# Units of the neighbour counts set between other products in the first stage of a graph, linear-attention and expert layer

### What is the reference?

```python
xn = layernorm(x)
# graph part: mean over the incoming edges, three layers, all four states joined
m = concat([h[dst], h[src] - h[dst]]) @ W + b
h = relu(segment_sum(m, dst) / max(count, 1))
gnn = concat([xn, h1, h2, h3]) @ Wf + bf
# attention part: 8 heads of 32 channels
q, k, v = split((xn @ w_qkv + b_qkv).reshape(N, 8, 96), 3)
k, v = layernorm(k) * kln_g + kln_b, layernorm(v) * vln_g + vln_b
ret = q @ (k.T @ v / N) + xn
mix = gelu(ret @ w1 + b1) @ w2 + b2 + xn
x = x + gnn + mix
# then a layer of 8 experts, two chosen for each node, which the change does not touch
x = x + experts(layernorm(x))
```

### What was edited?

The one-hot sums are cut into single units (`unit`). In the loop of keys and values a unit now stands behind each few matmuls of `keys_values` and `moments`; in the hidden products and in the first products two units stand behind every half or tile, and ScalarE copies them in the same order. Two batches are built and summed ahead of the loop, and the two behind the first products are gone. The edge keys are made before the last chunks of `xn` are split, their transposes go ahead of the first `keys_values`, and the ten transposes of `xn` use eight banks in place of four. The attention's bias rows are loaded and prepared first of all. The weights' lower halves are made by GpSimd in place of VectorE, from a copy scaled by ScalarE in place, and GpSimd's differences of the graph weights wait until the keys are made. In the folding chain the identity is added to `mT` by two matmuls and ScalarE copies the sum out; the batches beside it stand in another order. The diff, cut:

```diff
-        X_BANK = (2, 3, 0, 1)
+        X_BANK = (4, 5, 6, 7, 2, 3, 0, 1, 2, 3)
 
         NKV = NT // 2
-        HOT_FOLD = 2 * NKV
+        HOT_FOLD = 2 * NKV + 2
         HOT_H1 = HOT_FOLD + 3
         HOT_G = HOT_H1 + NC
-        HOT_LAST = HOT_G + NT // 2
         NHOT = NG // BG
-        assert HOT_LAST <= NHOT
-        assert SETS * HOT_H1 < 3 * UC and SETS * HOT_G <= 4 * UC
+        assert HOT_G + NT // 2 == NHOT
+        assert SETS * (HOT_FOLD + 2) <= 3 * UC and SETS * HOT_G <= 4 * UC
...
@@ -407,13 +406,13 @@
 
         @block.gpsimd
         def _(pool):
+            pool.memset(bkv[0:33, :], 0.0)
+            pool.memset(bout[0:34, :], 0.0).then_inc(S("bias0"), 1)
...
-            pool.memset(bkv[0:33, :], 0.0)
-            pool.memset(bout[0:34, :], 0.0)
...
-            pool.wait_ge(S("wqkv_in"), 16)
-            for k in range(KD):
-                ins = pool.tensor_copy(heads(wq[:, k], 0), wqkv[:, k].rearrange("p (h s c) -> p h s c", s=3, c=HC)[:, :, 0, :])
-            ins.then_inc(S("wq"), 1)
-            pool.wait_ge(S("w_in"), 128)
-            for l in range(3):
-                pool.tensor_tensor(stg[:, l, 0:2], stg[:, l, 0:2], stg[:, l, 2:4], ALU.subtract).then_inc(S("wd"), 1)
             pool.wait_ge(S("xt"), 2 * NC)
             pool.memset(kv_n[:, :, :, D + P:D + P + 1].rearrange("p u t o -> p (u t) o"), 1.0)
             pool.memset(kv_n[:, :, :, D + 2 * P + 1:D + 2 * P + 2].rearrange("p u t o -> p (u t) o"), 1.0).then_inc(S("kv_ones"), 1)
+            pool.wait_ge(S("w_in"), 128)
+            pool.wait_ge(S("keys"), 1)
+            for l in range(3):
+                pool.tensor_tensor(stg[:, l, 0:2], stg[:, l, 0:2], stg[:, l, 2:4], ALU.subtract).then_inc(S("wd"), 1)
+            for i, (hi, lo, raw) in enumerate(HALF_LIST):
+                pool.wait_ge(S("w_hi"), i + 1)
+                pool.tensor_tensor(lo, raw, hi, ALU.subtract).then_inc(S("w_lo"), 1)
...
+            v.wait_ge(S("bkv_in"), 2 * 16)
+            step(v.tensor_reduce(bsum[0:33], bkv[0:33].rearrange("p (s c) -> p s c", c=HC), AX_X, ALU.add))
+            v.scalar_tensor_tensor(bias_kv[0:33].rearrange("p (s c) -> p s c", c=HC), bsum[0:33].rearrange("p (s o) -> p s o", o=1).to_broadcast([33, 16, HC]),
+                                   -1.0 / HC, bkv[0:33].rearrange("p (s c) -> p s c", c=HC), ALU.mult, ALU.add).then_inc(S("bias"), 1)
...
+            v.wait_ge(S("bias_hi"), 2)
+            v.scalar_tensor_tensor(brow[32:33, :], bias_kv[32:33, :], WS, brow[32:33, :], ALU.mult, ALU.subtract)
+            v.scalar_tensor_tensor(bout16[32:34, :], bout[32:34, :], WS, bout16[32:34, :], ALU.mult, ALU.subtract)
...
-            v.wait_ge(S("bias_in"), 16 * BIAS_DMAS)
-            step(v.tensor_reduce(bsum[0:33], bkv[0:33].rearrange("p (s c) -> p s c", c=HC), AX_X, ALU.add))
-            v.scalar_tensor_tensor(bias_kv[0:33].rearrange("p (s c) -> p s c", c=HC), bsum[0:33].rearrange("p (s o) -> p s o", o=1).to_broadcast([33, 16, HC]),
-                                   -1.0 / HC, bkv[0:33].rearrange("p (s c) -> p s c", c=HC), ALU.mult, ALU.add).then_inc(S("bias"), 1)
...
-            for i in range(4):
-                x_low(i)
-            v.wait_ge(S("wkv_hi"), 1)
-            v.scalar_tensor_tensor(wkv_lo, wkvc, WS, wkv_hi, ALU.mult, ALU.subtract)
-            v.wait_ge(S("bias_hi"), 2)
-            v.scalar_tensor_tensor(brow[32:33, :], bias_kv[32:33, :], WS, brow[32:33, :], ALU.mult, ALU.subtract)
-            v.scalar_tensor_tensor(bout16[32:34, :], bout[32:34, :], WS, bout16[32:34, :], ALU.mult, ALU.subtract).then_inc(S("wkv_lo"), 1)
-            for i in range(4, 8):
+            for i in range(6):
                 x_low(i)
             v.wait_ge(S("win_in"), 2 * 16 * NC)
             v.tensor_scalar(ki, win_s, 31 * P, None, ALU.bitwise_and)
             step(v.tensor_tensor(ka, win_d, gbase.rearrange("p (c o) -> p c o", o=1).to_broadcast([P, NC, WIN]), ALU.subtract))
             v.scalar_tensor_tensor(kc, ka, 32.0 * P, ki, ALU.mult, ALU.add)
             v.tensor_tensor(klo, win_s, ki, ALU.subtract).then_inc(S("keys"), 1)
+            for i in range(6, 8):
+                x_low(i)
+            v.wait_ge(S("wkv_hi"), 1)
+            v.scalar_tensor_tensor(wkv_lo, wkvc, WS, wkv_hi, ALU.mult, ALU.subtract).then_inc(S("wkv_lo"), 1)
             for i in range(8, 2 * NC):
                 x_low(i)
...
-            def weight_low(i):
-                hi, lo, raw = HALF_LIST[i]
-                v.wait_ge(S("w_hi"), i + 1)
-                v.scalar_tensor_tensor(lo, raw, WS, hi, ALU.mult, ALU.subtract).then_inc(S("w_lo"), 1)
-
             v.wait_ge(S("keycols"), 1)
+            hot(0)
+            hot(1)
             variances(0)
-            hot(0)
+            hot(2)
             for j in range(NKV):
                 normalise(j)
-                hot(2 * j + 1)
+                hot(2 * j + 3)
                 if j + 1 < NKV:
                     variances(j + 1)
-                weight_low(j)
-                if j + 1 < NKV:
-                    hot(2 * j + 2)
-            weight_low(NKV)
-
-            hot(HOT_FOLD)
+                    hot(2 * j + 4)
+
+            v.wait_ge(S("bias_in"), 16 * BIAS_DMAS)
+            v.wait_ge(S("wqT_in"), 1)
...
-            hot(HOT_FOLD + 1)
-
-            v.wait_ge(S("mT"), 1)
-            for G in range(KD):
-                v.tensor_copy(retb[:, G:G + 1], ps[:, 2 + G, D:D + 1])
-                ins = v.tensor_copy(mT[:, G, :], ps[:, 2 + G, 0:D + 1])
-            step(ins)
-            for G in range(KD):
-                ins = v.tensor_tensor(mT[:, G, G * P:(G + 1) * P], mT[:, G, G * P:(G + 1) * P], ident, ALU.add)
-            ins.then_inc(S("mT_in"), 1)
-            hot(HOT_FOLD + 2)
+            for b in range(HOT_FOLD, HOT_H1):
+                hot(b)
...
-            for b in range(HOT_LAST, NHOT):
-                hot(b)
...
+            a.wait_ge(S("bias0"), 1)
+            bq4 = I["L0_mix_b_qkv"].rearrange("(o h s c) -> o s h c", o=1, s=3, c=HC)
+            for r in (0, 32):
+                a.dma_start(bkv[r:r + 1, :].rearrange("p (s h c) -> p s h c", s=2, c=HC), bq4[:, 1:3]).then_inc(S("bkv_in"), 16)
...
+            for i, n in enumerate(("vln_g", "vln_b")):
+                a.dma_start(gbkv[:, i], I[f"L0_mix_{n}"].partition_broadcast(P)).then_inc(S("bias_in"), 16)
+            a.wait_ge(S("bias"), 1)
+            a.activation(brow[0:33, :], bias_kv[0:33, :], ACT.Copy, scale=WS).then_inc(S("bias_hi"), 1)
+            a.wait_ge(S("bias_in"), 16 * BIAS_DMAS)
+            a.activation(bout16[0:34, :], bout[0:34, :], ACT.Copy, scale=WS).then_inc(S("bias_hi"), 1)
...
+            a.wait_ge(S("wqkv_in"), 16)
+            for k in range(KD):
+                ins = a.activation(heads(wq[:, k], 0), wqkv[:, k].rearrange("p (h s c) -> p h s c", s=3, c=HC)[:, :, 0, :], ACT.Copy)
+            ins.then_inc(S("wq"), 1)
...
-                a.activation(ht_hi[:, k, c * 512:(c + 1) * 512], ps[:, X_BANK[i % 4], :], ACT.Copy).then_inc(S("xt_hi"), 1)
-
-            x_high(0)
-            x_high(1)
+                a.activation(ht_hi[:, k, c * 512:(c + 1) * 512], ps[:, X_BANK[i], :], ACT.Copy).then_inc(S("xt_hi"), 1)
+
+            for i in range(4):
+                x_high(i)
             a.wait_ge(S("wkvc"), 1)
             a.activation(wkv_hi, wkvc, ACT.Copy, scale=WS).then_inc(S("wkv_hi"), 1)
-            for i in range(2, 6):
+            for i in range(4, 2 * NC):
                 x_high(i)
...
-            for i in range(6, 2 * NC):
-                x_high(i)
-            a.wait_ge(S("wqT"), 1)
-            a.activation(cols, ps[:, 6, 3 * P:4 * P], ACT.Copy)
-            a.activation(wqT[:, :, D], ps[:, 6, 3 * P + 104:3 * P + 104 + KD], ACT.Copy)
-            a.activation(wqT[:, :, 0:D], ps[:, 7, :].rearrange("p (g d) -> p g d", g=KD), ACT.Copy).then_inc(S("wqT_in"), 1)
...
-                a.activation(hi, raw, ACT.Copy, scale=WS).then_inc(S("w_hi"), 1)
-
-            def counts(b):
-
...
+                a.activation(raw, raw, ACT.Copy, scale=WS).then_inc(S("w_ws"), 1)
+                a.wait_ge(S("w_ws"), i + 1)
+                a.activation(hi, raw, ACT.Copy).then_inc(S("w_hi"), 1)
+
...
+            kv_square(0)
+            a.wait_ge(S("wqT"), 1)
+            a.activation(cols, ps[:, 5, 0:P], ACT.Copy)
+            a.activation(wqT[:, :, D], ps[:, 5, 104:104 + KD], ACT.Copy)
+            a.activation(wqT[:, :, 0:D], ps[:, 4, :].rearrange("p (g d) -> p g d", g=KD), ACT.Copy).then_inc(S("wqT_in"), 1)
             kv_root(0)
+            a.wait_ge(S("wkv_lo"), 1)
             a.wait_ge(S("w_in"), 128)
-            weight_high(0)
-            a.wait_ge(S("wkv_lo"), 1)
+            counts(0)
+            counts(1)
             for j in range(NKV):
-                counts(2 * j)
                 if j + 1 < NKV:
                     kv_square(j + 1)
-                counts(2 * j + 1)
+                counts(2 * j + 2)
+                for t in (2 * j, 2 * j + 1):
```

(216 more changed lines are left out.)

3 lines of the change are left out of this document (removed).

### What does the profiler show before the change?

One profiled execution on the slowest core, in us unless ns is written; L12 is line 12 of the kernel. 1 busy time (PEld: TensorE's weight loads), 2 busy tenths in 40 slices (PEclk: granted clock), 3 DMA queues, 4 the chain that ended last, 5 costly groups with the idle time before them and its releaser, 6 DMA issues. The chain is left out here.

```text
span 975.2 us, 19347 instructions
## 1 busy us (share of the span) xinstructions
PE 817.8 (84%) x6513; PEld 537.8 (55%) x6514; DVE 559.4 (57%) x1054; ACT 363.5 (37%) x828; POOL 171.6 (18%) x173
## 2 busy tenths in 40 slices
PE   0689966897899999999999998553999999999920
PEld 0545543454344444444444446552899999999910
DVE  6888975555282152221521258687577777777707
ACT  0567747433011021010210231850556556556510
POOL 6200000000011000011000011101244444444310
PEclk9799959998999999999999999555999999999975
DMA  9000000000000000000001343901011111111118
GB/s 294 13 1 1 2 1 1 1 2 1 0 1 0 1 0 1 0 0 1 0 1 43 135 166 132 321 1 65 29 43 52 45 43 48 48 43 51 35 49 286
DMA packets 33200, 47.68 MB, mean 49 GB/s; under 512 B 3692, under 2 KB 27752, under 8 KB 33032
## 3 DMA queue, kind: packets, MB, share of 16 engines
q1 hardware_dynamic: 27776, 34.82, 10.6%
q0 software_dynamic: 4544, 12.20, 3.9%
q10 hardware_dynamic: 840, 0.13, 0.1%
HBM read 36.18 MB, written 10.95 MB: 48 GB/s over the span
## 5 line engine op out<-in xcount | busy, mean ns | idle before, releaser
L1219 PE MATMUL ps<-mem 128*128 128x128 f16 (+3 forms) x1376 | 330.6, 266 | 12.8 <-DVE mem L950 4.4
L1220 PE MATMUL ps<-mem 128*128 128x128 f16 (+3 forms) x1376 | 332.1, 265 | 0.0
L1221 PE MATMUL ps<-mem 128*128 128x128 f16 (+3 forms) x1376 | 331.5, 265 | 0.0
L1412 PE MATMUL ps<-mem 128*128 (+2 forms) x1200 | 257.3, 376 | 1.9 <-issue 1.9
L1412 PEld LDWEIGHTS ps<-mem 128*128 128x128 f16 x1200 | 117.8, 98 | 139.0 <-issue 4.8
L1219 PEld LDWEIGHTS ps<-mem 128*128 128x128 f16 (+1 forms) x1376 | 135.3, 98 | 54.7 <-issue 11.8
L1221 PEld LDWEIGHTS ps<-mem 128*128 128x128 f16 (+1 forms) x1376 | 135.7, 99 | 32.5 <-issue 1.1
L1220 PEld LDWEIGHTS ps<-mem 128*128 128x128 f16 (+1 forms) x1376 | 135.4, 98 | 31.6 <-issue 0.7
L1199 ACT ACTIVATE mem<-ps,mem 128x128 f32<-128x128 f32 x352 | 95.8, 383 | 109.3 <-PE ps L1221 109.3
L476 POOL TENSOR_TENSOR mem<-mem 128x512 f32<-128x512 f32 (+1 forms) x30 | 37.7, 1277 | 512.2 <-ACT mem L1150 286.2
L789 DVE TENSOR_TENSOR mem<-ps,mem 128x512 f32 (+2 forms) x30 | 19.0, 674 | 189.5 <-PE ps L1412 188.8
(11 more groups left out here) (260 smaller groups left out, 798.6 us busy)
## 6 DMA issues: line engine op xcount, KB each, us to landing
mem<-L_ffn_W SPq DMA_DIRECT2D x16, 1024.0 KB, 7.6
mem<-yrows SPq DMA_DIRECT2D x8, 512.0 KB, 7.3
xrows<-mem SPq DMA_DIRECT2D x5, 512.0 KB, 8.8
out<-mem SPq DMA_DIRECT2D x4, 512.0 KB
mem<-x SPq DMA_DIRECT2D x2, 768.0 KB, 4.9
mem<-L_gnn_W SPq DMA_DIRECT2D x3, 512.0 KB, 9.5
mem<-L_gnn_Wf SPq DMA_DIRECT2D x4, 256.0 KB, 9.6
mem<-L_ffn_b SPq DMA_DIRECT2D x1, 1024.0 KB, 4.8
```

Source lines behind the costliest of these rows:

```text
L1219: pe.matmul(out_, w_hi, x_hi, start=first, stop=False)
L1220: pe.matmul(out_, w_hi, x_lo, start=False, stop=False)
L1221: return pe.matmul(out_, w_lo, x_hi, start=False, stop=last)
L1412: ins = pe.matmul(ps[:, bass.ds(2 * (c % 2) + f, 1), 0:n], g_[:, s_, f * P:(f + 1) * P], at[:, bass.ds(c * NT + s_, 1), 0:n], start=s_ == ...
```

### How fast was the old version?

| what | value |
|---|---|
| time, median of 3 runs | 977.66 us |
| time of the profiled execution | 976.79 us |
| its span | 975.2 us |
| PE busy | 817.8 us (84%) |
| DVE busy | 559.4 us (57%) |
| ACT busy | 363.5 us (37%) |
| POOL busy | 171.6 us (18%) |
| first graph layer's products begin at | 241.23 us |

### What happened to the run time?

Faster: a run takes 0.52% less time than it did.

The changed kernel takes 970.93 us (median of 8 runs, 969.13 to 975.13), the kernel before 975.87 us beside it (8 runs): a ratio of 0.9948 with a 95% interval of 0.9923 to 0.9972, so some 5 us are gained of the 27 us that were forecast. The profiled execution took 969.13 us with a span of 967.7 us, and the first graph layer's products begin at 234.93 us in place of 241.23. From there to the end both spans need nearly the same, 734.0 us before (975.2 - 241.23) and 732.8 us after.

What follows compares the result with a forecast made beforehand. No single engine was taken to bound the front part: TensorE waits in turn for ScalarE's copies and VectorE's tables. 15 + 5 + 4 + 4 + 3 - 4 = 27 us takes 977.66 to about 951 us, range 942 to 962.

Steps and rivals of the forecast that it cites:

- 15 of the 21.0 us as won: Front part: units placed between other products hide ScalarE's copies, winning 15 of TensorE's 21.0 us of waits for them.
- and 5 of the 7.7: Front part: two batches ready ahead of the loop win 5 of TensorE's 7.7 us of waits for one-hot tables.
- "about 4 us" before the loop: Before the loop: tables start some 8 us sooner, of which about 4 us remain after the two batches put there.
- "4 us" of costs: Set against the gains: 4 us for waiting on bias loads at the start and GpSimd's eleven subtractions slowing VectorE.
- "4 us" at the end: End of the front part: the two batches behind the first products leave, winning 4 us.
- "3 us" in the folding: Folding: it no longer waits for weight halves, winning 3 us.
- the way to a slower kernel: Late bias loads (some 15 us), GpSimd's fourteen subtractions (about 1 us each), longer ScalarE work: near 983 us; slower, chance 0.02.

### Why was the prediction wrong?

**The main cause.** The change cut the batches of counts into units and so took the wait for ScalarE away, but VectorE's order kept making each table just before its batch was once needed, and the first units are now needed half a batch earlier. In the hidden products and the first products TensorE then waited for VectorE instead: there its waits for ScalarE's copies went from 12.3 to 1.5 us, and its waits for tables from none to 14.7 us. With the tables made one batch earlier there, and nothing else changed, the kernel took 954.03 us in place of 970.93, and in the whole front part the waits for tables fell to 0.9 us. A gain of 27 us was forecast and about 5 us were measured, so this order is worth 16.9 of the 22 us that were missing (14.8 us in the two profiled executions, whose front parts end at 234.93 and 220.11 us). Most of the rest lies in the folding, which was forecast 3 us shorter and came out 3 us longer.

**Step by step.**

- "15 of the 21.0 us as won" from ScalarE's copies, "because ScalarE stays the tighter engine in the hidden products": the step that failed. 11.4 us of that wait did go, 10.8 us of it in the hidden and the first products, but there 14.7 us of waits for tables came in its place: VectorE, and not ScalarE, was the engine that came last, and ScalarE stood idle 1.12 us in a chunk. A chunk of hidden products went from 5.01 to 5.81 us, and a pair of tiles of the first products only from 5.89 to 5.76 us. In the loop, where two batches were ready ahead, the gain came through, 7.25 us for each pair of tiles in place of 7.93; no run tells the cut and the lead apart there. The step counted a removed wait as time without asking which engine would come last next.
- "and 5 of the 7.7" from the tables: these waits stood in the loop and the folding, and there they fell from 7.7 to 1.3 us, so this term held. What the sum put at nothing is the new waits for tables behind the folding. The prediction gave the two batches ready ahead of the loop as its reason; in VectorE's order that lead ends at the folding. Cut and lead only work together: with whole batches and the tables made one batch earlier the time was 967.69 us, with cut batches and no lead 970.93, with both 954.03.
- "about 4 us" before the loop, against "4 us" of costs for the bias loads at the start and for GpSimd's subtractions: the loop started 1.85 us later than before. Both parts were seen. The tables did start 5.4 us sooner, and the statistics 3.75 us later behind the bias load. With the bias rows prepared later the statistics were back at 14.53 us, but the loop gained only 1.1 us and the time nothing (971.48 us).
- "4 us" at the end: the two batches behind the first products were worth 5.6 us, from 8.82 to 3.22 us between the last tile and the layer.
- "3 us" in the folding: the start of the folding came 6.9 us sooner with the loop, but the folding itself took 15.99 us in place of 13.03, with the matmuls of the identity, a table that GpSimd's two last subtractions stretched, and two batches between its last product and the hidden products in place of one. With the subtractions on VectorE it took 14.22 us, but its products on TensorE then ran at a granted clock of 0.74 in place of 0.60, so how much of the loss is the subtractions' and how much the clock's stays open.
- GpSimd's subtractions, put at about 1 us each of VectorE's time in the way to a slower kernel: with all eleven on VectorE the kernel took 970.67 us, so nothing of them is seen in the time. They do stretch a table beside them from 1.21 to 1.81 us. The Trainium skill, SBUF — State Buffer, section "SBUF: two separate sides", says that VectorE and GpSimd share a pair of ports as an exclusive lock, which the loser waits for during a whole instruction, and that a VectorE operation with two SBUF inputs meets it against a GpSimd one that reads SBUF; the trace nearly agrees, since the stretched table, which has two inputs in SBUF, ends 1.08 us after GpSimd's subtraction, and 1.21 us is what it takes alone. The price was 0.6 us for this table and 1.9 us for the two beside the last two subtractions, in the folding, so 1 us each was the right size; in the loop it was off the path.

### What carries over to other kernels?

When a consumer's work is cut finer to hide one wait, its first piece is needed sooner, so the producer's order must move forward by the same amount; look at each engine's issue order around the new place, not only at the wait that is removed. A wait in a trace names the engine that came last: before counting it as won, ask which engine comes next, stage by stage, since the same edit here won 0.7 us for each pair in the loop and lost 0.8 us for each chunk behind it. The Trainium skill, Perfetto Trace Analysis, section "Optimization Strategy", says that consistent bubbles can mean too few buffers; here gaps of 1.6 to 2.5 us, one in each of four chunks, went away with the two buffers as they were, by making the table earlier.

### What did the runs show of the hardware that was not expected?

The time of the hidden products went with TensorE's granted clock from run to run of nearly the same instructions: 31.54 us at 0.95 after the change, 34.96 us at 0.85 with the work on the bias rows moved later, 35.90 us at 0.81 with the weights' halves on VectorE. The change of level can be read in the kernel after, behind the wait of 2.45 us that ended at 159.28 us (order of time, TensorE):

```profile
159.59 0.38 PE L1213 MATMUL ps<-mem 128*128 128x512 f16 x1
159.80 0.38 PE L1214 MATMUL ps<-mem 128*128 128x512 f16 x1
160.02 0.55 PE L1215 MATMUL ps<-mem 128*128 128x512 f16 x1
160.36 0.63 PE L1213 MATMUL ps<-mem 128*128 128x512 f16 x1
160.78 0.63 PE L1214 MATMUL ps<-mem 128*128 128x512 f16 x1
161.21 0.63 PE L1215 MATMUL ps<-mem 128*128 128x512 f16 x1
```

The matmuls of 512 columns start 0.21 us apart and then 0.42 us apart: the clock went from 2.4 to 1.2 GHz after TensorE had waited in each chunk. A chunk at a granted clock of 0.77 took 7.31 us (with the bias rows' work later), one at 1.00 took 5.80 to 5.81. What decides whether it falls stays open: TensorE waited 8.7 us in these products before the change and 8.5 us with whole batches and the tables one batch earlier, and the granted clock was 1.00 in the one and 0.89 in the other. So a gain made earlier can be lost in a later stage that waits often, and a change of 2 or 3 us in the front part can't be judged by the total alone.
